# Edge loop of a graph attention layer: pairs of tiles of one block, and gathered rows added by two engines

## The chip, the cores and the metric

The kernel runs on one core of a Trainium2 chip. Its metric is the device time of one execution in microseconds. The core has five engines with instruction streams of their own: TensorE (PE; matrix products, with weight loads listed apart as PEld), VectorE (DVE), ScalarE (ACT), GpSimd (POOL) and SyncE (SP). They wait for each other through semaphores.

## The reference

```python
h = layernorm(x)                                     # 12500 nodes x 256
x_l, x_r = h @ W_l.T + b_l, h @ W_r.T + b_r          # 4 heads x 64
# 200000 edges of 8 sub-graphs, and one self loop per node with the mean attribute of its edges
s = leaky_relu(x_l[src] + x_r[dst] + e_attr @ W_e.T, 0.2)
alpha = einsum('ehc,hc->eh', s, att)
ex = exp(alpha - segment_max(alpha, dst)[dst])
out = segment_sum(ex / denom[dst] * x_l[src], dst) + bias
x = x + (h + silu(out))
# second graph, on layernorm(x): 131072 edges among the first 8192 nodes, 4 heads x 4 experts, such a
# softmax over edges again, then per node the 2 best of 4 experts, each two layers with gelu, added to x
```

The softmax over the edges of a target node needs the maximum of the scores, the sum of the exponentials and the weighted sum of the source rows, four heads each. All comes out of one pass over the edges with a running maximum.

## The kernel before

Target nodes are split into 98 blocks of 128. A first part sorts the edges by block: each block's edges fill whole tiles of 128 edges, the last one padded, and every edge's record (source, place within the block, 16 attributes, a one) is scattered by GpSimd into `records`. The node stage writes the tables `xl_table` (260 columns: 64 values and a one per head), `xr_table` and `xh_table`. Then follow the edge loop of the first graph, a last stage per pair of blocks (self loops, residual, gates' inputs), the edge loop of the second graph ("ffn" in the code), and the experts.

An edge loop goes over groups of four tiles (`GROUP`), 415 of them in the first graph and 281 in the second. `run_groups` writes eight groups out (`UNROLL`) and rolls the rest into a loop of eight groups a turn. No scheduler is at work: each engine's stream is written by hand as a `body(t, left)` for group t, and works on neighbours of t in a fixed order, so that the engines overlap. In the first graph's loop of the kernel before:

- SyncE loads a group's records (L782) and, per tile, the 128 target rows of its block from `xr_table` (L788). GpSimd gathers four times 128 source rows (L801) into one of four slots; a gather waits until the group four earlier has been aggregated. It also issues the second graph's scatter (L597) in the first 32 turns.
- VectorE makes one-hot matrices of the place within the block (L989). TensorE transposes them and the records (L821, L823), ScalarE copies them out of the banks as `ohT`, as a penalty `pen` (0 or -1e30) and as `attrT` (L928 to L931).
- The argument of the leaky relu is summed in a bank by three products of 256 columns per tile: target rows (L839), attributes (L842), gathered rows by an identity (L844). ScalarE and VectorE make the leaky relu of two tiles at a time (L938, L1002), VectorE weighs it by `att` (L1020), reduces it to 16 scores (L1030) and splits these in two bf16 halves (L1033, L1038).
- Per tile TensorE writes the masked scores: one penalty product of 512 columns (L855) and eight products of 128 columns, for four heads and two halves (L860). VectorE takes their maximum over the 128 edges (L1053), updates the block's running maximum (L1083 to L1085) and the fall of it (L1088). TensorE brings the new maximum to the edges (L871), VectorE subtracts it (L994), ScalarE takes exponentials (L943, L961) and scales the gathered rows (L951).
- TensorE aggregates each tile by two products, 260 columns of rows and 17 of attributes (L880, L884). VectorE adds each tile's sums to the block's accumulator in `arena`, four instructions that scale and add one head each, and one for the attributes (L1069, L1071).

`AGG`, `SUM` and `MASKED` are two banks each, which alternate by tile or by half of a group.

## Time and profile before

| | us |
|---|---|
| three timed runs | 13632.23, 13637.85, 13653.98 |
| median | 13637.85 |
| profiled execution | 13638.96 |
| its span, first to last instruction | 13637.0 |

| engine | busy us in the span | share |
|---|---|---|
| TensorE, products | 10071.2 | 74% |
| VectorE | 9595.1 | 70% |
| GpSimd | 5704.9 | 42% |
| ScalarE | 3810.9 | 28% |

A share of the whole span mixes stages with different limits, so the stages and single groups are read below. The busy time of one product overlaps that of the next; the distance between two starts is what a product takes in a row of such products. The clock of TensorE is shown as a share of 2.4 GHz, so that 0.50 is 1.2 GHz.

### The profile page before, as it was taken

The page shows a single profiled execution, that of the slowest core. Times are in us where ns is not written, and L with a number is a line of the kernel's source. Part 1 is how long each engine was busy: PE and PEld are TensorE (multiplying, and loading weights), DVE is VectorE, ACT ScalarE, POOL GpSimd, SP SyncE. Part 2 cuts the span into 40 slices and gives each one's busy share as a digit, 9 for nine tenths or more (in the row PEclk, how much of TensorE's full clock was granted, in tenths as well). Part 3 has the DMA queues.
Part 4 walks back from the last instruction along what each step waited for, and adds up shares of the span by engine and source line. Part 5 has one row for each costly group of instructions (what it writes and reads, how often), then busy time and mean ns, then how long its engine had stood idle before and what let it go on. Part 6 is the DMA issues. An engine that isn't in the chain of part 4 may idle for free. (4 is left out here: it accounts for less than half of the span.)

```text
span 13637.0 us, 247593 instructions
## 1 busy us (share of the span) xinstructions
PE 10071.2 (74%) x63175; PEld 8364.0 (61%) x63175; DVE 9595.1 (70%) x33927; ACT 3810.9 (28%) x12095; POOL 5704.9 (42%) x5781
## 2 busy tenths in 40 slices
PE   0000266089999999999999985359999999979999
PEld 0000022078888888888888874247777777768887
DVE  7788777088888888888888887866666666631111
ACT  0000011044555455554545542111111111112222
POOL 0477777746666666663333320013333333310000
PEclk9999866599999999999999996556666666679999
DMA  1011133123333333333333332230000000100000
GB/s 64 7 12 12 32 79 77 19 79 82 84 85 85 85 81 85 84 84 83 84 82 83 84 78 66 73 35 7 7 6 6 7 7 6 7 24 17 17 17 15
DMA packets 1057632, 662.93 MB, mean 49 GB/s; under 512 B 627178, under 2 KB 997859, under 8 KB 1056416
## 3 DMA queue, kind: packets, MB, share of 16 engines
q1 hardware_dynamic: 787182, 328.27, 9.6%
q0 software_dynamic: 203136, 264.19, 9.4%
q10 hardware_dynamic: 66610, 64.40, 1.5%
q14 instruction: 667, 5.46, 0.1%
q8 instruction: 37, 0.61, 0.0%
HBM read 556.92 MB, written 99.34 MB: 48 GB/s over the span
## 5 line engine op out<-in xcount | busy, mean ns | idle before, releaser
L801 POOL DMA_INDIRECT wide<-xl_table,rec x1660 | 1673.4, 1008 | 2496.1 <-PE bank L884 1963.1
L1053 DVE TENSOR_REDUCE tmax<-bank 128x4 f32<-128x512 f32 x2784 | 1888.7, 690 | 792.2 <-PE bank L860 661.0
L860 PE MATMUL bank<-ident_b,score_lo 128*128 128x128 bf16 x11136 | 1931.0, 252 | 0.0
L860 PE MATMUL bank<-ident_b,score_hi 128*128 128x128 bf16 x11136 | 1925.1, 252 | 0.0
L801 POOL DMA_INDIRECT wide<-gate_table,rec x1124 | 1145.9, 1019 | 1843.5 <-PE bank L880 1480.5
L533 POOL DMA_INDIRECT records<-staged_rec,staged_slot x1563 | 1681.9, 1076 | 504.8 <-issue 463.7
L839 PE MATMUL bank<-wide 128*128 128x256 f32 (+1 forms) x5568 | 1459.0, 353 | 374.2 <-DMA wide<-xl_table,rec 301.9
L951 ACT ACTIVATE wide<-wide,weight 128x65 f32<-128x65 f32 x6640 | 1685.1, 341 | 13.4
L880 PE MATMUL bank<-wide 128*128 128x260 f32 (+1 forms) x5568 | 1527.5, 369 | 136.4 <-DVE wide L1048 73.2
L1069 DVE SCALAR_TENSOR_TENSOR arena<-arena,rescale,bank 128x65 f32 x6640 | 1427.8, 275 | 252.1 <-issue 213.2
L860 PEld LDWEIGHTS bank<-ident_b,score_lo 128*128 128x128 bf16 x11136 | 1290.9, 116 | 469.8 <-issue 247.6
L855 PE MATMUL bank<-pen,ident_b 128*128 128x512 bf16 x2784 | 1264.8, 454 | 43.9 <-DVE tmax L1053 43.9
L860 PEld LDWEIGHTS bank<-ident_b,score_hi 128*128 128x128 bf16 x11136 | 1269.3, 114 | 6.4
L839 PEld LDWEIGHTS bank<-wide 128*128 128x128 f32 x5568 | 924.7, 205 | 479.0 <-issue 289.5
L597 POOL DMA_INDIRECT records<-staged_rec,staged_slot x1024 | 1025.8, 1002 | 334.0 <-issue 305.9
L465 PE MATMUL bank<-arena,ones 128*128 128x98 f32 x4 | 1.5, 469 | 1575.0 <-DVE arena L392 1575.0
L880 PEld LDWEIGHTS bank<-wide 128*128 128x128 f32 x5568 | 919.6, 208 | 277.3 <-DVE wide L1048 149.6
L842 PE MATMUL bank<-we_sb,attrT 76*128 76x256 f32 x3320 | 998.9, 382 | 0.0
L844 PE MATMUL bank<-wide,ident 128*128 128x256 f32 x3320 | 995.8, 381 | 0.0
L465 PEld LDWEIGHTS bank<-arena,ones 128*128 128x128 f32 x4 | 1.0, 310 | 1575.5 <-DVE arena L392 1329.9
L821 PE MATMUL bank<-ident,wide 128*128 128x128 f32 x2784 | 540.6, 329 | 558.8 <-DVE wide L989 421.0
L871 PEld LDWEIGHTS bank<-new_max,wide 128*128 128x128 f32 x5568 | 929.9, 244 | 24.4 <-DVE fall L1088 1.5
(224 smaller groups left out, 18298.6 us busy)
## 6 DMA issues: line engine op xcount, KB each, us to landing
wide<-xr_table SPq DMA_DIRECT2D x1660, 128.0 KB
records<-staged_rec,staged_slot POOLq DMA_INDIRECT x2587
wide<-xl_table,rec POOLq DMA_INDIRECT x1660
wide<-adst_table SPq DMA_DIRECT2D x1124, 2.0 KB
wide<-gate_table,rec POOLq DMA_INDIRECT x1124
records<-wide SPq DMA_DIRECT2D x4, 3942.5 KB, 24.5
rec<-records SPq DMA_DIRECT2D x415, 38.0 KB
xl_table<-wide ACTq DMA_DIRECT2D x49, 260.0 KB, 2.7
```

The source lines that it names most:

```text
L533: nc.gpsimd.indirect_dma_start(out=out_rows, out_offset=bass.IndirectOffsetOnAxis(ap=staged_slot[0:r, o, j:j + 1], axis=0), in_=staged_rec ...
L597: nc.gpsimd.indirect_dma_start(out=out_rows, out_offset=bass.IndirectOffsetOnAxis(ap=staged_slot[:, 0, j:j + 1], axis=0), in_=staged_rec2[ ...
L801: nc.gpsimd.indirect_dma_start(out=tab[:, o, j * g.width:(j + 1) * g.width], out_offset=None, in_=gathered[g], in_offset=bass.IndirectOffs ...
L839: last = nc.tensor.matmul(dst, ohT[:, o, j, :], trow[:, t.half, j * width:(j + 1) * width], start=True, stop=not is1)
L842: nc.tensor.matmul(dst, attrT[:, o, :], we_sb[:, j, :], start=False, stop=False)
L844: last = nc.tensor.matmul(dst, ident[:, :], row, start=False, stop=True)
L855: nc.tensor.matmul(bank[:, :].rearrange("p (h e) -> p h e", h=HEADS), ident_b[:, :], pj.unsqueeze(1).broadcast_to([P, HEADS, P]), start=Tr ...
L860: last = nc.tensor.matmul(bank[:, h * P:(h + 1) * P], half[:, t.half, c:c + 1].broadcast_to([P, P]), ident_b[:, :], start=False, stop=(h = ...
L880: last = nc.tensor.matmul(AGG[j % 2][:, 0:g.sums], oh[:, o, j, :], tab[:, o, j * g.width:j * g.width + g.sums], start=True, stop=True)
L951: last = nc.scalar.activation(row, row, ACT.Copy, scale=weight[:, j * HEADS + h:j * HEADS + h + 1])
L1053: nc.vector.tensor_reduce(tmax[:, j, :], MASKED[j % 2][:, :].rearrange("p (h e) -> p h e", h=HEADS), AX.X, ALU.max).then_inc(s.m_read, 1)
L1069: nc.vector.scalar_tensor_tensor(a[:, c], a[:, c], r, bank[:, c], ALU.mult, ALU.add)
```

## The change

The first graph's loop gets functions of its own (`sync_gnn_loop`, `pool_gnn_loop`, `tensor_gnn_loop`, `scalar_gnn_loop`, `vector_gnn_loop`); the second graph's loop does what it did.

1. Tiles 2p and 2p + 1 of a group are of one block. Each block's edges are padded to 256 instead of 128. Target rows are loaded once a pair, both tiles are aggregated into one bank by accumulating products of 277 columns (the attributes now lie behind the gathered row, where ScalarE copies them), and maximum, rescaling and accumulator are handled once a pair. Scaling and adding the sums are two VectorE instructions a pair.
2. The leaky relu is written as a linear part and a part of |s|. The linear part comes from four more columns of `xl_table` (now 264 columns) and one product with the attributes; the part of the target row is the same for all edges of a node and is left out, as it cancels in the softmax. The part of |s| is ScalarE's `Abs`, weighed and reduced as before. The constants are folded in `vector_fold`, ahead of the node stage.
3. For pair 0 TensorE adds the gathered rows by the identity as before; for pair 1 VectorE adds them to the two tiles' sums (`add_rows`).
4. The two bf16 halves of the 16 scores are transposed once (`score_transpose`), copied by VectorE (`turn`), and each head's masked product is one with a selecting matrix of 32 rows instead of two with an identity.
5. The second graph's scatter goes in chunks of 16 instead of 32, in 48 turns of the first graph's loop; the rest, 16 chunks, is issued in the last stage of the first graph (`pool_rstd`).

```diff
+PAIR = 2
+ROWS_ON_PE = (0,)
-        tiles = (edges + BLOCKS * (P - 1)) // P
+        tiles = (edges + BLOCKS * (run * P - 1)) // (run * P) * run
-G1 = Graph("gnn", 200000, 32, DIMS, HEADS * (DIMS + 1), 2 + EDGE_DIM + 1, EDGE_DIM + 1)
+G1 = Graph("gnn", 200000, 32, DIMS, HEADS + HEADS * (DIMS + 1), 2 + EDGE_DIM + 1, EDGE_DIM + 1, 2)
...
+                wait(sp, s.s_psum[1], t.g - 1)
+                for p in range(PAIR):
+                    sp.dma_start(trow[:, t.half, p * FEAT:(p + 1) * FEAT],
+                                 xr_table[bass.ds(regs[2 * p] * P, P), :]).then_inc(s.trow[t.half], 16)
...
+                pool.wait_ge(s.rec[t.rec], t.rec_uses * 16 + 16)
+                wait(pool, s.agg_psum, (t.g - (SLOTS - 1)) * PAIR)
...
+            def sums(t, p):
+                o = t.slot
+                wait(pe, s.size[p] if p in ROWS_ON_PE else s.added[p], t.g)
+                if p == 0:
+                    wait(pe, s.ohT, (t.g + 1) * 3)
+                    wait(pe, s.trow[t.half], t.half_uses * 32 + 32)
+                if p in ROWS_ON_PE:
+                    wait(pe, s.tab[o], t.uses * 64 + 64)
...
+            def score_transpose(t):
+                wait(pe, s.split, t.g + 1)
+                nc.tensor.transpose(SCORE_T, score_split[:, t.half, :], ident_b[:, :]).then_inc(s.scoreT_psum, 1)
...
+            def masked(t, j):
+                for h in range(HEADS):
+                    c = j * HEADS + h
+                    last = nc.tensor.matmul(MASKED[j % 2][:, h * P:(h + 1) * P],
+                                            select[:, c:c + 1].broadcast_to([2 * GROUP * HEADS, P]), scoreT[:, t.half, :], start=False, stop=(h == HEADS - 1))
+                last.then_inc(s.m_psum, 1)
...
+                penalty(t, 0)
+                penalty(t, 1)
+                wait(pe, s.scoreT, t.g + 1)
+                masked(t, 0)
+                masked(t, 1)
+                if left >= 1:
+                    sums(t.near(1), 1)
+                if left >= 2:
+                    transposes(t.near(2))
+                for j in (2, 3):
+                    penalty(t, j)
+                    masked(t, j)
+                if left >= 1:
+                    linear(t.near(1))
+                if not start:
+                    aggregate(t.near(-1), 0)
+                if left >= 2:
+                    sums(t.near(2), 0)
+                if not start:
+                    aggregate(t.near(-1), 1)
+                edge_max(t)
+                if left >= 1:
+                    score_transpose(t.near(1))
...
-                n.link(nc.vector.scalar_tensor_tensor(s, s, SLOPE, s, ALU.mult, ALU.max))
+                n.link(nc.vector.scalar_tensor_tensor(s, s, -1.0, s, ALU.mult, ALU.max))
...
+                n.link(nc.vector.tensor_tensor(col(24), col(24), nxl[:, o, :, 0:HEADS], ALU.add))
+                n.link(nc.vector.tensor_tensor(col(24), col(24),
+                                               banks[6 + o][:, 0:2 * HEADS].rearrange("p (t h) -> p t h", t=2),
+                                               ALU.add))
```

TensorE, from the first two tiles' masked products of a group to its third tile. L821 and L875 transpose the one-hot matrices, L823 and L876 the records. Before, a third tile follows the transposes directly:

```order
L860 MATMUL bank<-ident_b,score_hi 128x128
L860 MATMUL bank<-ident_b,score_lo 128x128
L821 MATMUL bank<-ident,wide 128x128 x4
L823 MATMUL bank<-ident,rec 76x128
L855 MATMUL bank<-pen,ident_b 128x512
L860 MATMUL bank<-ident_b,score_hi 128x128
```

After, four products of 256 columns for pair 1 of the next group stand between (L890 target rows, L892 attributes; L915 is the penalty, L922 the masked product):

```order
L915 MATMUL bank<-pen,ident_b 128x512 x2
L922 MATMUL bank<-scoreT,select 128x128 x8
L890 MATMUL bank<-wide 128x256
L892 MATMUL bank<-we_sb,attrT 128x256
L890 MATMUL bank<-wide 128x256
L892 MATMUL bank<-we_sb,attrT 128x256
L875 MATMUL bank<-ident,wide 128x128 x4
L876 MATMUL bank<-ident,rec 76x128
L915 MATMUL bank<-pen,ident_b 128x512
L922 MATMUL bank<-scoreT,select 128x128 x4
```

So these four products moved from the end of the group to the place between the second and the third tile.

TensorE at the end of a group and the start of the next. Before, the second pair's sums, the maxima to the edges, and the first tile's products:

```order
L842 MATMUL bank<-we_sb,attrT 128x256
L844 MATMUL bank<-wide,ident 128x256
L871 MATMUL bank<-new_max,wide 128x4 x4
L855 MATMUL bank<-pen,ident_b 128x512
L860 MATMUL bank<-ident_b,score_hi 128x128
```

After, with the second pair's aggregation (L942), the maxima to the edges (L933) and the transpose of the scores (L909):

```order
L896 MATMUL bank<-wide,ident 128x256
L942 MATMUL bank<-wide 128x277 x2
L933 MATMUL bank<-new_max,wide 128x4 x4
L909 MATMUL bank<-ident_b,score_split 32x128
L915 MATMUL bank<-pen,ident_b 128x512 x2
L922 MATMUL bank<-scoreT,select 128x128 x8
```

The 256-column products ahead of the maxima are gone from this place, and a transpose that waits for VectorE's scores stands in front of the next group's products.

VectorE at the end of a group and the start of the next. Before, the last accumulation (L1069, L1071), the one-hots, the shift by the maximum, and the maxima of the tiles:

```order
L1069 SCALAR_TENSOR_TENSOR arena<-arena,rescale,bank 128x65
L1071 ISA
L1071 TENSOR_TENSOR arena<-arena,bank 128x17
L989 TENSOR_TENSOR wide<-iota,rec 128x512
L771 TENSOR_LOAD gate_rows
L994 TENSOR_TENSOR shifted<-score,bank 128x16
L1053 TENSOR_REDUCE tmax<-bank 128x4 x2
```

After, the scores are reduced (L1093), joined with the linear part (L1094), split (L1095, L1096), and the transposed scores are copied (L1102) behind the one-hots (L1057):

```order
L1093 TENSOR_REDUCE score<-staged_attr 128x16
L1094 TENSOR_TENSOR score<-score,tile_base 128x16
L1095 CAST score_split<-score 128x16
L1096 TENSOR_TENSOR score_split<-score,score_split 128x16
L1125 TENSOR_TENSOR arena<-arena,bank 128x277
L1057 TENSOR_TENSOR wide<-iota,rec 128x512
L1102 COPY scoreT<-bank 32x128
L824 TENSOR_LOAD gate_rows
L1062 TENSOR_TENSOR shifted<-score,bank 128x16
L1107 TENSOR_REDUCE tmax<-bank 128x4 x4
```

The copy that TensorE needs for the next group's masked products is now VectorE's last step of a group.

## Rows read from the trace of the kernel before

**Rows 1.** Windows by stage: first graph's loop, its last stage, second graph's loop.
```profile
core 0: us, PE busy (x) PEld busy (x) DVE busy (x) ACT busy (x) POOL busy (x), PEclk, DMA share, GB/s
2740.00:8257.00 5517.00, 5071.80 (x36759) 4446.32 (x36759) 4866.66 (x18549) 2758.63 (x9490) 2703.93 (x2768) 0.98 0.31 83
8257.00:9058.00 801.00, 308.56 (x1058) 210.79 (x1058) 615.30 (x1512) 132.77 (x350) 33.79 (x49) 0.51 0.28 66
9058.00:12121.00 3063.00, 2733.18 (x18046) 2320.88 (x18047) 1987.75 (x9331) 433.50 (x1137) 1161.96 (x1125) 0.64 0.10 8
```

**Rows 2.** Timeline of GpSimd: start, duration, operation, [idle before, releaser], first graph.
```profile
7404.86 0.95 POOL L801 DMA_INDIRECT wide<-xl_table,rec  x1 [7.77 <-PE bank L884]
...
7408.87 0.95 POOL L801 DMA_INDIRECT wide<-xl_table,rec  x1 [0.30 <-issue]
7417.57 0.95 POOL L801 DMA_INDIRECT wide<-xl_table,rec  x1 [7.74 <-PE bank L884]
```

**Rows 3.** Timeline of TensorE, one plain group of the first graph.
```profile
7406.58 0.95 PE L871 MATMUL bank<-new_max,wide 128*128 128x4 f32 x8
7407.39 0.38 PE L855 MATMUL bank<-pen,ident_b 128*128 128x512 bf16 x1
7407.60 0.22 PE L860 MATMUL bank<-ident_b,score_hi 128*128 128x128 bf16 x1
...
7408.71 0.61 PE L821 MATMUL bank<-ident,wide 128*128 128x128 f32 x4
...
7409.26 0.38 PE L855 MATMUL bank<-pen,ident_b 128*128 128x512 bf16 x1
...
7412.69 0.67 PE L839 MATMUL bank<-wide 128*128 128x256 f32 x2 [0.66 <-DMA wide<-xl_table,rec]
...
7415.36 0.60 PE L880 MATMUL bank<-wide 128*128 128x260 f32 x2
...
7416.60 0.68 PE L839 MATMUL bank<-wide 128*128 128x256 f32 x2
```

**Rows 4.** Waits in 3000 to 8000 us: total us, times, longest.
```profile
PE bank L839 <- DMA wide<-xl_table,rec: 249.7, 331, 2.0
```

**Rows 5.** Timeline of VectorE, the same group.
```profile
7408.25 1.35 DVE L1053 TENSOR_REDUCE tmax<-bank 128x4 f32<-128x512 f32 x2 [0.42 <-PE bank L860]
7409.52 0.68 DVE L1002 SCALAR_TENSOR_TENSOR staged_attr<-bank,staged_attr 128x512 f32<-128x512 f32 x1
7410.12 1.35 DVE L1053 TENSOR_REDUCE tmax<-bank 128x4 f32<-128x512 f32 x2
7411.40 0.16 DVE L1083 TENSOR_SCALAR old_max<-max 128x4 f32 x1
...
7411.61 0.68 DVE L1002 SCALAR_TENSOR_TENSOR staged_attr<-bank,staged_attr 128x512 f32<-128x512 f32 x1
...
7417.24 1.22 DVE L1030 TENSOR_REDUCE score<-staged_attr 128x16 f32<-128x1024 f32 x1
7418.49 0.17 DVE L1033 CAST score_hi<-score 128x16 bf16<-128x16 f32 x1
7418.70 0.17 DVE L1038 TENSOR_TENSOR score_lo<-score,score_hi 128x16 bf16<-128x16 f32 x1
```

**Rows 6.** The loop's stop: timeline of VectorE and of TensorE, then a window.
```profile
7423.95 0.17 DVE L994 TENSOR_TENSOR shifted<-score,bank 128x16 f32<-128x16 f32 x1 [3.50 <-issue]
...
7424.27 1.09 PE L821 MATMUL bank<-ident,wide 128*128 128x128 f32 x4 [2.69 <-DVE shifted L994]
...
7427.50:7428.00 0.50, 0.50 (x7) 0.49 (x6) 0.14 (x2) 0.50 (x4) 0.00 (x0) 0.97 0.00 0
```

**Rows 7.** Second graph's loop: two windows, and TensorE's timeline within them.
```profile
9616.00:9618.00 2.00, 1.51 (x10) 1.34 (x10) 1.75 (x16) 1.02 (x2) 0.00 (x0) 1.00 0.00 0
9618.00:9620.00 2.00, 1.65 (x11) 1.32 (x11) 1.54 (x11) 0.22 (x1) 0.41 (x1) 0.72 0.00 0
...
9616.35 0.62 PE L880 MATMUL bank<-wide 128*128 128x20 f32 x4 [0.45 <-DVE wide L1048]
```

**Rows 8.** Timeline of VectorE, first instruction after the node stage's work.
```profile
2708.88 0.69 DVE L1670 CAST gate_rows<-arena 128x1024 bf16<-128x1024 f32 x1 [332.90 <-POOLq L548]
```

More of the change, by code:

```diff
@@ L41, with __init__ @@
 class Graph:
[L46 removed]
+    def __init__(self, name, edges, chunk, dims, width, words, extra, run):
         self.name, self.edges, self.chunk = name, edges, chunk
@@ new lines, in pool_gnn_loop, with gather @@
+        def pool_gnn_loop(pool):
+            g, s = G1, sig[G1]
+            def gather(t):
+                o = t.slot
+                pool.wait_ge(s.rec[t.rec], t.rec_uses * 16 + 16)
+                wait(pool, s.agg_psum, (t.g - (SLOTS - 1)) * PAIR)
+                settle(pool, s_settled)
+                for j in range(GROUP):
+                    nc.gpsimd.indirect_dma_start(
+                        out=tab[:, o, j * g.row:j * g.row + g.width], out_offset=None, in_=xl_table,
+                        in_offset=bass.IndirectOffsetOnAxis(ap=rec[:, t.rec, j * g.words:j * g.words + 1], axis=0)
+                    ).then_inc(s.tab[o], 16)
+            run_all(pool, g.groups, gather, lambda k, o: pool_scatter2(pool, k, o), SCATTER2_RUNS)
@@ L890, in body @@
                 masked(t, (0, 1))
-                if is1:
-                    if left >= 2:
-                        transposes(t.near(2))
-                    masked(t, (2, 3))
-                else:
-                    if not start:
-                        edge_max(t.near(-1))
-                    masked(t, (2, 3))
-                    if left >= 2:
-                        transposes(t.near(2))
+                if not start:
+                    edge_max(t.near(-1))
+                masked(t, (2, 3))
+                if left >= 2:
+                    transposes(t.near(2))
                 if not start:
@@ L963, in body @@
             def body(t, left):
-                if left >= 1 and is1:
-                    relus(t.near(1))
                 if not (isinstance(t.g, int) and t.g == 0):
@@ L1116, in maxima_and_scores @@
                 falls(t)
-                if more and is1:
-                    total(u)
-                    split(u)
                 add(3)
-            ACC_LINKS = 0 if is1 else GROUP
-            SCORE_LINKS = 2 if is1 else 1
+            ACC_LINKS = GROUP
+            SCORE_LINKS = 1
             PER = SCORE_LINKS + ACC_LINKS + GROUP
@@ L1133, in body @@
                     before_regs, regs = list(r8)[:GROUP], list(r8)[GROUP:]
-                if is1 and not start:
-                    shift(t.near(-1))
                 tile_max(t, (0, 1))
-                if not is1 and not start:
+                if not start:
                     shift(t.near(-1))
```

529 lines of the change are left out of this document (386 added, 143 removed).

## The prediction, made before the changed kernel had run

> **What bounds the kernel now.** I read the windows by stage first. The edge loop of the first graph fills 5517 of the 13637 us of the span, TensorE busy for 92% of it and VectorE for 88%, at a granted clock of 0.98 [rows 1]. It handles 415 groups of four tiles, so a group costs 13.29 us. That mean hides a rhythm: the gathers of two successive groups start 12.71 us apart, at 7404.86 and 7417.57 [rows 2], but once in eight groups, at the end of the rolled loop, VectorE stands for 3.50 us with nothing to wait for, and the next group starts late [rows 6]. So 12.71 is a plain group and 0.58 is each group's share of the stop.
>
> Two chains fit the 12.71. One is the gathers: the last aggregation ends just before 7416.74, GpSimd starts 0.83 later, the four gathers take from 7404.86 until TensorE may go on at 7412.69 (7.83) [rows 2, 3], then the six products of two tiles take 2.67 and the two aggregations 1.38 (one pair is 1.24 from 7415.36 to 7416.60, the other is 0.14 longer). Sum 12.71. Over 5000 us, 376 groups, the waits name that landing 331 times [rows 4]. The other is VectorE, whose only idle time in this group is 0.42 us [rows 5]: it needs 12.3 us. Freeing one chain would buy 0.4 us.
>
> **More groups.** Tiles now come in pairs of one block, so each block is padded to 256 edges. (200000 + 98 x 255) / 256, cut off, is 878 pairs, 1756 tiles, 439 groups against 415. Every group must become 5.5% cheaper before anything is gained: the break-even is (5517 - 20) / 439 = 12.52 us, the 20 being the last stage's cost (below).
>
> **TensorE per group.** It loses 16 of 32 masked products at 0.056 us (two tiles take 1.32 us, the first penalty product 0.21 of its 0.66) [rows 3]; two of twelve 256-column products at 0.445; and the four 17-column ones, 0.14 each. It gains one 16-column product and one small transpose. New sum: transposes 0.55, ten products 4.45, four penalties 0.84, sixteen masked 0.90, four aggregations of 277 columns 1.92 (an estimate, 2.67 / 6 by 277 / 256), products with the maxima 0.81, the two small ones 0.3: 9.8 us. Alone it would be a gain of 439 x (12.71 - 9.8). It is not alone.
>
> **VectorE per group and the new cycle.** The scores now leave VectorE last (L1102), after the one-hots. TensorE then does, in this order (the order excerpts): masked products of two tiles 0.45, four 256-column products 1.78, transposes 0.55, penalty and masked products of the third tile 0.43. That is 3.21 us, and about 0.35 for the two hand-overs (the transposes at 7424.27 start 0.15 after the shift of 7423.95 has ended [rows 6]; the 0.2 until a maximum starts is an estimate). VectorE's third maximum starts at 3.56 us; its first two fill only 1.27, so it idles. From there on it has, with durations from [rows 5] as distances of starts:
> - two maxima 1.27; the added rows, two halves of the weighing and the one-hots, 512 elements each at 0.60: 2.40;
> - the reduction 1.25 and three short linked steps at 0.21: 1.88;
> - old sums scaled (260) and new ones added (277), twice each. No such row exists; bounds are 0.17 (a short step's own duration) and 0.60 (512 elements). I interpolate to 0.35: 1.40;
> - two triples for the maxima 0.42, three steps at 0.08, the copy of the transposed scores 0.20;
> - waits for an earlier step's end, about four of 0.1: 0.4.
>
> That is 8.2 us, and the cycle is 3.56 + 8.2 = 11.8. ScalarE is busy for 2759 of 5517 us [rows 1], and two new copies and a size a group leave it well under 11.8. Without anything else a group is 11.8 + 0.58 = 12.38, the loop 5435.
>
> **The clock.** On this timetable TensorE ends the second aggregation at about 8.6 us, does 0.8 of 4-column products, waits 1.3 for the split scores, does a tiny transpose and two penalties (0.42), waits 0.5, does the masked products, and starts long products again at 12.4. So in some 3.8 us of each group it streams few columns. The loop before has only the 0.81 of 4-column products and the 0.66 wait, apart from each other, and is granted 0.98. The edge loop of the second graph has such a stretch in each group: 20- and 4-column products with waits such as 0.45. There the clock is 1.00 in 9616 to 9618, 0.72 on average in the next 2 us, so it falls within them, and is 0.64 over the stage [rows 1, 7]: it goes to 1.2 GHz behind that stretch though no single wait is long. Here it should fall likewise. After the loop's stop the four transposes of 7424.27 take 1.09 instead of 0.61, and the clock is back at 7427.5: some 3.3 us at 1.2 GHz [rows 3, 6], which costs 1.7 us of TensorE's work. The fall comes just when masked products, sums and transposes are on VectorE's path. Bounds per group: 0 (clock as before) and 3.2 (the 3.21 us path wholly at half speed). I take 1.5, a fall of that length in nine groups of ten, since the second graph's mean of 0.64 lies near the low level's 0.50.
>
> The Trainium skill, "TensorE: Matmul & The Clock Gate", section "HAM oscillation — how this bites in real kernels", puts the fall down to idle gaps of TensorE, longer than either wait of 1.3 and 0.5 here. By that rule the clock would hold and the loop take 5435; the rows of the second graph speak against it.
>
> **The sum.** Group 11.8 + 0.58 + 1.5 = 13.88; 439 of them 6093 instead of 5517: +576. The last stage of the first graph gets two linked steps of 0.21 in each of 49 pairs of blocks on its VectorE path: +20. The 256 scatters moved there are hidden on GpSimd: at most six a pair at 1.34 (a third of 7404.86 to 7408.87 [rows 2]), 8 us of a pair's 16 (801 / 49 [rows 1]). The attention's folding in front of the node stage is hidden by the first graph's scatter, behind which VectorE waits 333 us until 2708.88 [rows 8]; if that cover were gone it would cost about 10. The scatter of the second graph spread over 48 instead of 32 turns has GpSimd at 4 + 2 instructions a group, 8.0 us of 13.9: nothing. 13639 (this execution; the median is 13638) + 576 + 20 = **14235 us**.
>
> **Rivals.**
> A, the forecast: as above, 14235. For it: the 3.8 us stretch and [rows 7]. Against it: penalties sit in the middle of the stretch.
> B, the clock holds: cycle 11.8, total 13639 - 5517 + 5435 + 20 = 13577, faster by 0.45%. Its place is the stretch around L909 and L915; it decides if the clock costs less than 12.52 - 12.38 = 0.14 us a group.
> C, the gathers still set the pace: 0.83 + 7.83 + 2.67 + 0.96 (two aggregations) = 12.29, with the stop 12.87, total 13639 - 5517 + 5650 + 20 = 13792. For it: the slot rule is as before, a gather waits for the group four earlier. Against it: target rows are now loaded once a pair and at another time, so the gathers should land sooner; two target loads fewer is half of their bytes. The Trainium skill, "DMA: Bandwidth & Descriptors", section "Anatomy of one DMA — SWDGE (gpsimd) path", has about 2 us fixed for one such transfer, where [rows 2, 3] show 3.82 from the last gather's start to TensorE's; by the page the chain would be near 11.7 and set nothing.
> D, VectorE never waits for the third tile's products (TensorE runs far enough ahead): 8.2 + 1.27 + 0.08 = 9.6, with the stop 10.2, total 12610. Against it: the scores are written last, so TensorE cannot run ahead.
>
> **Chances.** A 0.58; B 0.26; C 0.10; D 0.06. A is slower; B, with 0.4 us of error in VectorE's list, is 0.16 faster, 0.05 within, 0.05 slower; C is 0.09 slower, 0.01 within; D faster. About 0.2% is what a measurement of this kernel can tell from no change. Faster 0.22, same 0.06, slower 0.72. The range goes from just under B, 13560, to 14700, which is A with 2.55 us a group lost to the clock (439 x 1.05 more); D and the clock's full bound of 3.2 are left out.
>
> **What would show it.** Right: a plain group of 13 to 14 us; a granted clock of 0.82 to 0.92 over the loop, with drops near the end of each group's aggregations; VectorE idle at L1107 for 1.5 to 4 us a group, released by L922; TensorE's waits at L909 and L922 on VectorE; no wait for the gathers. Wrong: a clock of 0.97 or more (B); TensorE waiting at L890 or L896 for gathered rows in most groups (C); maxima without idle time before them (D); a VectorE list off by over 0.5 us; the loop's stop much longer or shorter than 4.6 us in eight groups.

## The result, and the profile after

| | us |
|---|---|
| changed kernel, median of four runs | 14341.62 (14332.80 to 14347.98) |
| before, median of four runs | 13643.76 (13632.23 to 13653.98) |
| ratio, 95% interval | 1.0511 (1.0493 to 1.053) |
| profiled execution of the changed kernel, its span | 14346.4, 14344.8 |

The change costs 5.1%. The forecast was 14235; the time lies 107 us above it and within the range. The windows by stage of the changed kernel answer to [rows 1]: first graph's loop, its last stage, second graph's loop.

```profile
2740.00:8957.00 6217.00, 5555.60 (x28095) 4146.84 (x28096) 4155.72 (x11852) 2943.85 (x10537) 2509.16 (x2656) 0.86 0.23 60
8957.00:9760.00 803.00, 317.08 (x1118) 243.94 (x1117) 609.34 (x1493) 122.64 (x298) 332.47 (x362) 0.50 0.30 67
9760.00:12760.00 3000.00, 2704.18 (x17950) 2297.84 (x17948) 1956.43 (x9283) 425.01 (x1121) 1184.41 (x1117) 0.64 0.09 6
```

The loop takes 6217 us where it took 5517. The granted clock went from 0.98 to 0.86, inside the 0.82 to 0.92 of the forecast. VectorE has 711 us less to do and the loop is 700 longer, so the time is in waits. I take the start of the shift by the maxima (L1062, before L994) as a group's mark. From the first to the last of them in the loop, groups are 14.12 us apart, before 13.33: that is 666 of the 707 us between the two profiled executions. From the loop's last shift to the second graph's first one it is 817.4 us instead of 799.0, and the second graph's loop took 24 us longer, although nothing in it changed. That loop's groups were 10.41 to 10.61 us in the kernels below, so 24 us lies within what that loop differs by from run to run; no run says why.

The waits in 3000 to 8000 us, 357 groups (columns: total us, times, longest), answer to [rows 4]:

```profile
DVE tmax L1107 <- PE bank L922: 996.6, 614, 4.9
PE bank L890 <- DMA wide<-xl_table,rec: 203.6, 162, 2.7
PE bank L909 <- DVE score_split L1096: 170.8, 163, 1.5
PE bank L922 <- DVE scoreT L1102: 59.1, 187, 0.3
```

VectorE stands 2.8 us a group in front of its maxima, released by the masked scores: forecast. TensorE waits at L909 and L922 for VectorE: forecast. In 162 of 357 groups it waits for the gathered rows: this was forecast not to happen. These are mostly other groups than the 163 with the wait at L909; only 19 groups have both, and 306 have one of the two.

TensorE's timeline, the end of one group and the start of the next:

```profile
6136.98 1.10 PE L942 MATMUL bank<-wide 128*128 128x277 f32 x4
6137.91 0.95 PE L933 MATMUL bank<-new_max,wide 128*128 128x4 f32 x8
6140.17 0.23 PE L909 MATMUL bank<-ident_b,score_split 128*32 128x128 bf16 x1 [1.31 <-DVE score_split L1096]
6140.34 0.61 PE L915 MATMUL bank<-pen,ident_b 128*128 128x512 bf16 x2
6141.27 0.73 PE L922 MATMUL bank<-scoreT,select 32*128 32x128 bf16 x8 [0.32 <-DVE scoreT L1102]
6141.93 1.22 PE L890 MATMUL bank<-wide 128*128 128x256 f32 x2
6142.94 1.06 PE L892 MATMUL bank<-we_sb,attrT 76*128 76x256 f32 x2
```

This is the stretch of the forecast, part by part: 0.8 of four-column products, 1.3 of waiting, transpose and two penalties, another wait, masked scores. It begins at 6137.91 and the long products begin 4.0 us later. Two products of 256 columns then take 1.06 us; at full clock they take 0.60 (6003.05 below has the same line). The clock has fallen behind the stretch.

GpSimd and TensorE around a group in which the gathers end last:

```profile
6007.17 0.98 POOL L860 DMA_INDIRECT wide<-xl_table,rec  x1 [5.48 <-PE bank L942]
...
6011.00 0.95 POOL L860 DMA_INDIRECT wide<-xl_table,rec  x1 [0.30 <-issue]
...
6021.55 1.08 POOL L860 DMA_INDIRECT wide<-xl_table,rec  x1 [7.00 <-PE bank L942]
```

```profile
6002.52 0.69 PE L890 MATMUL bank<-wide 128*128 128x256 f32 x2 [0.74 <-ACT attrT L992]
6003.05 0.60 PE L892 MATMUL bank<-we_sb,attrT 76*128 76x256 f32 x2
...
6006.15 0.95 PE L933 MATMUL bank<-new_max,wide 128*128 128x4 f32 x8
...
6015.24 1.10 PE L890 MATMUL bank<-wide 128*128 128x256 f32 x2 [0.86 <-DMA wide<-xl_table,rec]
6016.14 1.06 PE L892 MATMUL bank<-we_sb,attrT 76*128 76x256 f32 x2
...
6020.53 0.95 PE L933 MATMUL bank<-new_max,wide 128*128 128x4 f32 x8
```

From the first gather to TensorE it is 8.07 us, sums and second aggregation take 5.29, and 1.02 later the next group's gather starts: 14.38, the whole distance of the two groups' gathers. The sums ran partly at 1.2 GHz; at full clock, in the group before, sums and aggregation are 3.63 (6002.52 to 6006.15), and the chain would be 12.7. This group is one of the late ones. By the trace's landing events, over 426 groups of the loop, the last landing comes 7.27 us behind the first gather's start in the median (6.59 at the tenth, 7.69 at the ninetieth percent), and TensorE starts 0.14 later; the usual chain is then 7.4 + 3.63 + 1.02, some 12.1 at full clock.

VectorE, one group:

```profile
6008.48 0.20 DVE L1102 COPY scoreT<-bank 32x128 bf16<-32x128 bf16 x1
...
6012.41 1.34 DVE L1107 TENSOR_REDUCE tmax<-bank 128x4 f32<-128x512 f32 x2 [1.95 <-PE bank L922]
...
6020.73 0.45 DVE L1125 TENSOR_TENSOR arena<-arena,bank 128x277 f32 x1 [0.89 <-PE bank L942]
...
6021.69 0.20 DVE L1102 COPY scoreT<-bank 32x128 bf16<-32x128 bf16 x1
```

From the end of the copy to the third maximum: 3.73. From there to the end of the next copy: 9.48, 0.89 of it a wait, so a list of 8.6. Together 12.3 at full clock. Two chains of nearly one length, 12.1 (12.7 where a landing is late) and 12.3, and over both of them the clock: the experiments had to tell these three apart.

### The profile page after: what moved, and what is told of

Read it like the earlier page. It is cut to its first block and busy times, and to the rows that moved or that the text cites. A ratio compares the mean times of both kernels' runs of the same rounds, so it can differ in the third digit from the quotient of the medians.

```text
span 14344.8 us, 214253 instructions
## 1 busy us (share of the span) xinstructions
PE 10645.8 (74%) x55120; PEld 8187.7 (57%) x55120; DVE 8873.9 (62%) x27212; ACT 3987.5 (28%) x13135; POOL 5845.3 (41%) x5973
## 5 line engine op out<-in xcount | busy, mean ns | idle before, releaser
L890 PE MATMUL bank<-wide 128*128 128x256 f32 x3512 | 1396.7, 487 | 339.3 <-DMA wide<-xl_table,rec 308.3
L892 PE MATMUL bank<-we_sb,attrT 76*128 76x256 f32 x3512 | 1303.2, 459 | 0.0
L890 PEld LDWEIGHTS bank<-wide 128*128 128x128 f32 x3512 | 755.7, 233 | 611.4 <-issue 311.1
L942 PE MATMUL bank<-wide 128*128 128x277 f32 x3512 | 1084.0, 434 | 1.7 <-ACT wide L1017 1.7
L1274 PE MATMUL bank<-ident_b,score_lo 128*128 128x128 bf16 x4496 | 990.6, 297 | 0.0
L1274 PE MATMUL bank<-ident_b,score_hi 128*128 128x128 bf16 x4496 | 984.8, 295 | 0.0
L892 PEld LDWEIGHTS bank<-we_sb,attrT 76*128 76x128 f32 x3512 | 839.0, 239 | 168.6
L1274 PEld LDWEIGHTS bank<-ident_b,score_lo 128*128 128x128 bf16 x4496 | 630.3, 140 | 261.7 <-issue 226.5
L942 PEld LDWEIGHTS bank<-wide 128*128 128x128 f32 x3512 | 687.4, 206 | 126.8 <-issue 2.5
L1876 PE MATMUL bank<-arena,wide 128*128 (+1 forms) x3136 | 722.5, 382 | 0.0
L922 PEld LDWEIGHTS bank<-scoreT,select 32*128 32x128 bf16 x7024 | 408.5, 96 | 547.2 <-DVE scoreT L1102 274.4
```

Of the source, the lines that this page charges most:

```text
L890: nc.tensor.matmul(dst, ohT[:, o, j, :], trow[:, t.half, p * FEAT:(p + 1) * FEAT], start=True, stop=False)
L892: last = nc.tensor.matmul(dst, attrT[:, o, :], we_sb[:, j, :], start=False, stop=p not in ROWS_ON_PE)
L942: last = nc.tensor.matmul(AGG[p][:, 0:g.acc], oh[:, o, j, :], tab[:, o, j * g.row + HEADS:(j + 1) * g.row], start=(j % 2 == 0), stop=(j % ...
L1274: last = nc.tensor.matmul(bank[:, h * P:(h + 1) * P], half[:, t.half, c:c + 1].broadcast_to([P, P]), ident_b[:, :], start=False, stop=(h = ...
L1876: last = nc.tensor.matmul(banks[c][:, 0:2 * P].rearrange("p (t n) -> p t n", t=2), w1_sb[:, e, r, c * P:(c + 1) * P], z[:, :, r * P:(r + 1 ...
```

## The experiments

The loop of each kernel in one table. Each ratio is to the kernel before as timed beside it (medians of 13612 to 13644 us). "Group" is the mean distance of the shifts, "plain" the median distance, "clock" the granted clock in 3000 to 8000 us; for late_release_turn, whose loop ends at 7874, this takes in a piece of the last stage, and over its loop alone the clock is 0.95.

| kernel | us, median | ratio to before (95%) | group | plain | clock |
|---|---|---|---|---|---|
| before | | 1 | 13.33 | | 0.99 |
| changed | 14341.6 | 1.0511 (1.0493 to 1.0530) | 14.12 | 14.00 | 0.87 |
| pairs_before | 13999.7 | 1.0272 (1.0253 to 1.0290) | 13.43 | | 0.99 |
| fill | 13722.3 | 1.0063 (1.0041 to 1.0084) | 12.71 | 12.41 | 1.00 |
| control | 14450.6 | 1.0602 (1.0584 to 1.0621) | 14.26 | 13.71 | 0.98 |
| release | 14348.4 | 1.0530 (1.0511 to 1.0550) | 14.14 | 13.96 | 0.85 |
| turn | 14107.0 | 1.0323 (1.0273 to 1.0372) | 13.63 | 13.64 | 0.89 |
| rows_pe | 14604.8 | 1.0726 (1.0708 to 1.0744) | 14.83 | 14.43 | 0.86 |
| rows_dve | 14410.0 | 1.0584 (1.0566 to 1.0602) | 14.35 | 14.23 | 0.81 |
| late | 13688.2 | 1.0041 (1.0028 to 1.0053) | 12.66 | 11.51 | 0.94 |
| late_fill | 13746.9 | 1.0080 (1.0063 to 1.0097) | 12.80 | 11.75 | 0.95 |
| late_fill_release | 13549.3 | 0.9933 (0.9917 to 0.9950) | 12.33 | 11.57 | 0.96 |
| late_release_turn | 13256.5 | 0.9741 (0.9725 to 0.9757) | 11.66 | 10.71 | 0.94 |
| late_release_turn_fill | 13456.9 | 0.9884 (0.9868 to 0.9901) | 12.13 | 11.13 | 0.94 |

### Only more groups: pairs_before

```diff
-        tiles = (edges + BLOCKS * (P - 1)) // P
+        tiles = (edges + BLOCKS * (run * P - 1)) // (run * P) * run
```

> The kernel before, with one thing of the change alone: each block's edges are padded to 256 instead of 128, so that the first graph's loop has 439 groups instead of 415. Nothing else of the loop differs.
> My step (a group costs the same 13.29 us whatever it holds): 13638 + 24 x 13.29 = 13957 us, 13930 to 13980.
> Rival (groups of padding are cheaper, or the sorting gains from fewer kinds of blocks): under 13900.

13999.7 against 13624.6 of the kernel before beside it: +375, 56 more than my step has. 24 groups at 13.33 are 320; the rest of the loop's growth is 0.1 us on each of 439 groups, for which I have no row. More than half of the change's 707 us is therefore the padding alone, and the other edits together cost some 330 rather than bringing the 375 back.

### The clock: fill and control

```diff
+            def fill(count):
+                for _ in range(count):
+                    nc.tensor.matmul(OHT[:, 0:P], ident[:, :], ident[:, :], start=True, stop=True)
...
                 penalty(t, 1)
+                fill(2)
                 wait(pe, s.scoreT, t.g + 1)
...
                 edge_max(t)
+                fill(5)
                 if left >= 1:
                     score_transpose(t.near(1))
```

> The changed kernel, with seven more products per group on TensorE that nobody reads: identity by identity, 128 columns of 32 bits, about 0.22 us each at full clock. Two stand after the four-column products and ahead of the scores' transpose's wait, and five behind it, in the wait for the copied scores (exact places in the diff). They add work to TensorE and nothing to any other engine.
> Theory 1 (the clock falls behind the stretch in which TensorE streams few columns, and that costs the time over 12.15 us a group, the median of groups without a moment at 1.2 GHz): the granted clock in the first graph's loop goes from 0.86 to 0.94 or more, a group from 14.15 to 12.6 to 13.3 us, the whole kernel to 13660 to 13970 us although TensorE has 1.5 us more work per group.
> Rival (the clock is a by-product; the cycle is set by VectorE's list and its waits): no gain, 14340 us or up to 14900 if the added products push the masked ones back.

```diff
                 if left >= 2:
                     sums(t.near(2), 0)
+                fill(7)
                 if not start:
                     aggregate(t.near(-1), 1)
```

> The same seven unread products per group as in the run before, but all of them in a place where TensorE already streams long products back to back: behind the sums of pair 0 two groups ahead, ahead of the second aggregation.
> Theory 1 (what counts is where few columns stream): the stretch behind the second aggregation is as empty as in the changed kernel, so the clock falls as before (0.84 to 0.90), and 1.5 us more of work lie ahead of the aggregation: the same or slower, 14300 to 14900 us.
> Rival (it is the sum of TensorE's work per group that keeps the clock up, wherever it stands): about the time of the run before it.
> Rival (the clock is a by-product): no faster than 14340.

The window of 3000 to 8000 us of the changed kernel, of fill and of control (columns as in [rows 1]):

```profile
3000.00:8000.00 5000.00, 4501.86 (x22868) 3361.84 (x22867) 3382.52 (x9642) 2396.07 (x8579) 2144.96 (x2279) 0.87 0.23 61
```

```profile
3000.00:8000.00 5000.00, 4892.50 (x30810) 3938.63 (x30809) 3752.14 (x10665) 2655.25 (x9481) 2281.62 (x2458) 1.00 0.25 67
```

```profile
3000.00:8000.00 5000.00, 4508.21 (x27772) 3533.23 (x27772) 3369.36 (x9617) 2358.96 (x8544) 2152.29 (x2271) 0.98 0.22 60
```

One row of the waits in this window, of control:

```profile
PE bank L890 <- DMA wide<-xl_table,rec: 421.1, 314, 3.2
```

Fill (as the diff has it, five of the seven stand ahead of the scores' transpose and two ahead of the wait for the copied scores): TensorE has 1.5 us more to do in every group, and the kernel is some 610 us faster. The clock is at 1.00, and the 298 falls of the clock that the trace of the changed kernel has in this loop have become 4. Theory 1 holds, and the rival that calls the clock a by-product is out. The gain is 14.12 - 12.71 = 1.41 us a group, net of what the added products themselves cost. Not all of it need be the clock: TensorE's waits for gathered rows are gone too (7 left in this window), and the median last landing comes 6.63 us behind the first gather's start instead of 7.27. But release, below, takes these waits away alone and gains nothing.

Control has the clock back too, 0.98, where theory 1 said 0.84 to 0.90. The first rival was right on the clock and wrong on the time, since control gained nothing; 14451 lies within theory 1's range and above the 14340 of the by-product rival. But control did not hold the quiet stretch as it was. GpSimd and TensorE:

```profile
5994.60 1.08 POOL L860 DMA_INDIRECT wide<-xl_table,rec  x1 [6.32 <-PE bank L947]
...
6009.25 1.08 POOL L860 DMA_INDIRECT wide<-xl_table,rec  x1 [7.16 <-PE bank L947]
```

```profile
6003.03 0.69 PE L890 MATMUL bank<-wide 128*128 128x256 f32 x2 [0.74 <-ACT attrT L998]
...
6005.72 1.72 PE L914 MATMUL bank<-ident 128*128 128x128 f32 x14
...
6008.22 0.95 PE L938 MATMUL bank<-new_max,wide 128*128 128x4 f32 x8
6009.10 0.23 PE L909 MATMUL bank<-ident_b,score_split 128*32 128x128 bf16 x1
...
6010.35 0.70 PE L890 MATMUL bank<-wide 128*128 128x256 f32 x2
```

The added products delay TensorE, so that the scores are there when it asks for them: both waits of the stretch are gone from the whole window, and from 6008.22 to the long products at 6010.35 it is 2.13 us, where the stretch of 6137.91 had 4.0. (In the changed kernel it is 2.1 to 4.0, by what a group waits for.) In fill the stretch is as long, 3.95 in the median, but filled. So the two runs agree with theory 1, a long quiet stretch brings the clock down, and do not separate the place of the added work from its amount.

8.43 from the first gather to the sums, 5.19 for sums, added products (1.56) and aggregation, 1.03 to the next gather: 14.65, the whole distance. The added products stand on the gathers' chain. With this kernel's median landing of 7.42 for the 8.43 of the group above, that chain is 7.42 + 0.14 + 5.19 + 1.03 = 13.8, and a plain group is 13.71; TensorE waits for gathered rows in 314 of 356 groups. Rival C's chain exists, and without the 1.56 it is 12.2, about as long as VectorE's 12.3: control won back the clock and spent it there.

### The gathers' release

```diff
-                wait(pool, s.agg_psum, (t.g - (SLOTS - 1)) * PAIR)
+                wait(pool, s.agg_psum, (t.g - (SLOTS - 1)) * PAIR - 1)
                 settle(pool, s_settled)
                 for j in range(GROUP):
+                    if j == 2:
+                        wait(pool, s.agg_psum, (t.g - (SLOTS - 1)) * PAIR)
+                        settle(pool, s_settled)
```

> The changed kernel, but gathers 0 and 1 of a group wait only for the first pair's aggregation of the group four earlier (the slot's first two tiles are free then), gathers 2 and 3 for the second pair's, as before. This lets a group's gathers start some 2 us earlier.
> Theory 2 (the transfers are late for pair 0's sums: TensorE waits for them in 162 of 357 groups, 0.57 us a group on the mean, and 127 of 299 falls of the clock lie there): waits for gathered rows at the target rows' product all but vanish, falls of the clock are fewer (0.88 to 0.93 granted), the kernel takes 13950 to 14200 us.
> Rival (the gathers only follow a loop that VectorE and TensorE's clock have made slow): the waits vanish but the time stays within 14300 to 14360, since the wait moves to VectorE's scores.

The waits for gathered rows are gone from the list, and the time is the same to 7 us: the rival. TensorE and VectorE in this kernel (L912 is the transpose of the scores, L925 the masked products, L1105 the copy):

```profile
6004.81 0.23 PE L912 MATMUL bank<-ident_b,score_split 128*32 128x128 bf16 x1 [1.23 <-DVE score_split L1099]
...
6005.91 0.62 PE L925 MATMUL bank<-scoreT,select 32*128 32x128 bf16 x8 [0.33 <-DVE scoreT L1105]
...
6007.53 1.06 PE L893 MATMUL bank<-wide 128*128 128x256 f32 x2
```

```profile
6005.65 0.20 DVE L1105 COPY scoreT<-bank 32x128 bf16<-32x128 bf16 x1
...
6011.26 1.34 DVE L1110 TENSOR_REDUCE tmax<-bank 128x4 f32<-128x512 f32 x2 [3.63 <-PE bank L925]
```

Most groups now look like the forecast: wait, few columns, a fall of the clock. The path from the copy to the third maximum takes 5.41 here instead of 3.73. Of 314 falls 279 lie within 2 us behind the copy. In the changed kernel these were 171 of 298, and another 121 lay 6 to 9 us behind it, where TensorE waits for gathers. Taking one cause of waits away moved the falls to the other.

### VectorE's copy earlier: turn

```diff
-                if left >= 3:
-                    onehots(t.near(3))
                 if left >= 1:
                     turn(u)
+                if left >= 3:
+                    onehots(t.near(3))
```

> The changed kernel with one move on VectorE: the copy of the transposed scores stands ahead of the one-hot matrices, 0.6 us earlier in the group, so that TensorE's wait between the transpose of the scores and the masked products is shorter. The shift by the maxima stays where it was.
> Theory 1 (this copy is on the cycle): up to 0.6 us a group less, and a shorter stretch of few columns, so the clock a little higher: 13900 to 14150 us.
> Rival (the time goes with the clock in steps: either a group loses half speed or not, and 0.6 us of shorter stretch doesn't change that): 14200 to 14340 us, the clock within 0.02 of 0.86.

14107, with its four runs from 13998 to 14139: theory 1's range. A group is 0.49 us shorter, for 0.60 taken off the path. The clock rose by 0.02 only, as the rival had it, but that is not nothing: the loop has 1352 us at 1.2 GHz instead of 1696, and half of the difference is 0.39 us a group. How much of the 0.49 is the shorter path and how much the clock, this run does not tell.

### Which engine adds the gathered rows: rows_pe, rows_dve

```diff
-ROWS_ON_PE = (0,)
+ROWS_ON_PE = (0, 1)
```

> The changed kernel with the gathered rows of both pairs added by TensorE: two more products of 256 columns a group (0.87 us), no addition by VectorE (0.60 less).
> Theory 1 (the cycle runs over pair 1's sums, which stand ahead of the third tile's masked scores): TensorE's 0.87 lies on the path to the third maximum, VectorE's 0.60 is taken off the list behind it, so a plain group is 0.3 longer at full clock; the longer row of long products may lift the clock a little: between 14200 and 14500 us.
> Rival (VectorE's work sets the cycle, not the path over TensorE): 0.60 less a group, 14080 us or less.

```diff
-ROWS_ON_PE = (0,)
+ROWS_ON_PE = ()
```

> The changed kernel with the gathered rows of both pairs added by VectorE: two products of 256 columns less a group on TensorE, one addition of 512 elements (0.60 us) more on VectorE.
> Theory 1: TensorE's sums of pair 0 no longer wait for gathered rows (0.57 us a group in the changed kernel, and the clock's falls behind that wait go with it), but VectorE's list, which is on the cycle, grows by 0.60, and TensorE streams 0.87 us less of long products, so the clock falls below 0.86: 14300 to 14700 us.
> Rival (TensorE's wait for gathered rows and what it does to the clock is the larger part of the loss): the clock rises to 0.90 or more and the kernel takes under 14200 us.

rows_pe, 14605, is slower than even theory 1's bound of 14500. TensorE's sums of pair 1 and the transposes behind them:

```profile
6003.98 1.14 PE L890 MATMUL bank<-wide 128*128 128x256 f32 x2
...
6008.37 0.60 PE L875 MATMUL bank<-ident,wide 128*128 128x128 f32 x4
```

Six products stand here for four, and they take 4.39 us. That is the usual value, the median over the groups is 4.38; the changed kernel's four take 1.84 at full clock, 3.57 where the clock is down, 2.63 in the median. The added 0.87 was priced at full clock, but lies where the clock is down. rows_dve, 14410, is theory 1: TensorE no longer waits for gathers, yet the clock is 0.81 and a group 14.35. So the changed kernel's split, one pair each, is the best of the three in this order of the work. It doesn't save the change, since it puts 1.78 us of sums in front of VectorE's third maximum.

### The third maximum freed: late

```diff
                 masked(t, 1)
-                if left >= 1:
-                    sums(t.near(1), 1)
                 if left >= 2:
                     transposes(t.near(2))
                 for j in (2, 3):
                     penalty(t, j)
                     masked(t, j)
                 if left >= 1:
+                    sums(t.near(1), 1)
```

and on VectorE `add_rows(u, 1)` moves behind `maximum(t, regs, 1)`.

> The changed kernel with one move: TensorE writes the masked scores of the third and fourth tile ahead of the four 256-column products of pair 1, so that VectorE's third maximum no longer waits for these; VectorE adds the gathered rows of pair 1 after the maxima. Nothing is added or removed.
> Theory 1 (the path from the copied scores to the third maximum, 3.56 us in my list, is on the cycle, and the clock on top): the third maximum comes 1.8 us earlier, VectorE's idle time at the maxima falls from 2.8 us a group to under 1, the plain group from 14.0 to 12.2 to 13.0 us, the kernel to 13550 to 13900 us. Since TensorE has the same work in a shorter group, the clock rises above 0.86.
> Rival (the cycle is the gathers', 12.29 us in rival C of the prediction): the maxima come earlier but the group stays above 13.3, and TensorE's wait for gathered rows grows beyond 0.6 us a group.

13688, 650 us less than the changed kernel from one move that adds and removes nothing; the kernel is within the expected range, the plain group of 11.5 below it. Its waits in 3000 to 8000 us, 399 groups:

```profile
PE bank L890 <- DMA wide<-xl_table,rec: 258.2, 350, 4.2
DVE tmax L1107 <- PE bank L922: 159.2, 498, 1.2
```

The idle time before the maxima went from 2.8 to 0.4 us a group, the clock from 0.87 to 0.94. TensorE waits for gathers in 350 of 399 groups: they are now the bound, as its rival said, but at a plain 11.5 us instead of over 13.3. GpSimd and TensorE:

```profile
6005.27 1.07 POOL L860 DMA_INDIRECT wide<-xl_table,rec  x1 [3.79 <-PE bank L942]
...
6009.17 0.95 POOL L860 DMA_INDIRECT wide<-xl_table,rec  x1 [0.30 <-issue]
```

```profile
6004.23 0.95 PE L933 MATMUL bank<-new_max,wide 128*128 128x4 f32 x8
...
6012.03 0.70 PE L890 MATMUL bank<-wide 128*128 128x256 f32 x2 [0.57 <-DMA wide<-xl_table,rec]
```

From the first gather to TensorE it is 6.76 us here, 8.07 in the changed kernel; the fourth gather's landing takes 2.86 instead of 4.24. With 1.04 and 3.61 (6000.62 to 6004.23) this chain is 11.4. SyncE issues the two loads of target rows (256 KB) at 6010.48, 1.3 us behind the start of the fourth gather; in the changed kernel at 6011.46, 0.46 behind it. That the loads hold the gather up fits every trace: in the changed kernel the last landing comes 3.51 us behind the fourth gather's start in the 261 groups whose loads are issued at most 1.0 us after that start, and 2.80 in the 165 whose loads come later; in control, where all loads come by then, it is 3.50, in late, where all but one come later, 2.81. So a part of late's gain may come by the gathers, whose last landing is at 6.73 in the median instead of 7.27. No run moved the loads alone.

### The moves together: late_fill, late_fill_release, late_release_turn, late_release_turn_fill

These combine the diffs above; the first two have `fill(1)` behind the penalties and `fill(3)` behind the products with the maxima, where fill has 2 and 5; the last has `fill(1)` in both places.

> The move of the run called late (third and fourth tile's masked scores ahead of pair 1's sums) together with four of the seven unread products, 0.22 us each, in TensorE's two waits: three behind the four-column products, one ahead of the wait for the copied scores.
> With seven of them and without the move the clock was 1.00, a plain group 12.41 us, and TensorE nearly without a wait in it.
> Theory 1: TensorE has 10.7 us of work a group, VectorE about 8.5 + 1.3 + 1 = 10.8: a plain group of 11.0 to 11.5 us if nothing else binds, 13100 to 13350 us in all.
> Rival (the gathers, which wait for the second pair's aggregation of the group four earlier, set 12.29 us in rival C): a plain group of 12.0 to 12.5 us, TensorE waiting for gathered rows in most groups, 13450 to 13700 us in all.

> As the run before it, and gathers 0 and 1 of a group wait only for the first pair's aggregation of the group four earlier (as in the run called release, which alone gained nothing).
> Theory 1 with rival C true: the gathers' chain is shortened by some 2 us, a plain group of 11.0 to 11.5 us, 13100 to 13350 us, clearly below the run before it.
> If the gathers' chain does not bind at full clock: the same as the run before it, within 0.3%.

> Three moves together, nothing added: the third and fourth tile's masked scores ahead of pair 1's sums (late), gathers 0 and 1 released by the first pair's aggregation (release), the copy of the transposed scores ahead of the one-hots (turn).
> Theory 1: late gave 12.66 us a group, with TensorE's wait for gathered rows in 282 of 322 groups; the release takes that away, the earlier copy takes about 0.5 off VectorE's idle time. A plain group of 10.8 to 11.4, mean 11.6 to 12.2 with the stop of the loop, if the clock stays above 0.93: 13200 to 13480 us.
> Rival (without unread products the clock falls as it did in the run called release, to 0.85): 13600 us or more.

> The same three moves, and two unread products of 0.22 us a group: one behind the four-column products, one ahead of the wait for the copied scores, instead of the four in the run that took 13549 us, where VectorE waited 0.34 us a group for the transposed scores behind three of them.
> Theory 1: a plain group of 10.8 to 11.3 us and a clock of 0.96 or more: 13150 to 13400 us, a little below the run without them if the clock fell there.
> Rival (VectorE's list and TensorE's work both are near 11.4 by now, so that moves gain nothing more): 13500 to 13560.

Three of these four, those with added products, missed their theory's bounds. late_fill, 13747, is above both of its theories and slower than late. In late_fill_release, 13549 and below late_fill by 198 us, VectorE waits for the transposed scores behind the three products (3000 to 7000 us, 323 groups), in late_release_turn_fill behind one (328 groups), and in late_release_turn, with none, for 0.08 us of a group:

```profile
DVE scoreT L1112 <- PE bank L912: 124.4, 323, 0.7
```

```profile
DVE scoreT L1112 <- PE bank L912: 172.3, 328, 0.8
```

```profile
DVE scoreT L1105 <- PE bank L912: 28.1, 85, 0.5
```

With the three moves and no such product the kernel takes 13256 us, 2.6% less than before and some 7.5% less than the changed kernel. Its window, and VectorE's timeline (L1065 the shift, L1110 the maxima):

```profile
3000.00:8000.00 5000.00, 4696.82 (x26835) 3632.11 (x26833) 4147.48 (x11496) 2758.44 (x10061) 2408.93 (x2586) 0.94 0.28 72
```

```profile
6000.25 0.17 DVE L1065 TENSOR_TENSOR shifted<-score,bank 128x16 f32<-128x16 f32 x1
6000.38 1.29 DVE L1110 TENSOR_REDUCE tmax<-bank 128x4 f32<-128x512 f32 x2
6001.89 1.34 DVE L1110 TENSOR_REDUCE tmax<-bank 128x4 f32<-128x512 f32 x2 [0.22 <-PE bank L925]
...
6010.96 0.17 DVE L1065 TENSOR_TENSOR shifted<-score,bank 128x16 f32<-128x16 f32 x1
```

VectorE now hardly waits; a plain group, 10.71, is its own list. So in this order of work the clock needs no filling: 0.95 over the loop without, 0.94 with two added products, which only cost 0.4 us of a plain group. What is left is the loop's stop: by place in the turn of eight, six groups take 10.7 to 11.0 us, the last two 13.7 and 15.1. That is 7.4 us a turn, 0.9 of the 11.66.

## Why the prediction was right or wrong, point by point

**More groups.** 24 groups more were the first term, and pairs_before shows it: +375, where 24 x 13.29 is 319. Right in kind, short by 56.

**VectorE's path.** Measured 3.73 and 8.6 in the group above, for the forecast 3.56 and 8.2. The twelve masked products on the path take 0.54 and 0.33 us, where 0.056 each would be 0.67 together: 0.2 more. In the list the waits for an earlier step's end are 0.15, not 0.1. The list was off by under 0.5. The mechanism, the copied scores as VectorE's last step and four long products ahead of the third tile, is shown by late: with them moved away, VectorE's wait fell from 2.8 to 0.4 us a group, more than the 0.5 by which the gathers land sooner there.

**The clock.** The stretch came as described, and the clock fell behind it. Its price was undersized: 1.5 a group, from falls of 3.3 us in nine groups of ten. The trace has 298 falls in 438 groups, fewer, but of 5.7 us each: 1696 us at 1.2 GHz in the loop, 3.9 us a group, and half of it is lost work, 1.9. The groups without a moment at 1.2 GHz (132 of 438) have a median of 12.15, the mean over all is 14.12: 2.0. The term missed a second place, the wait for gathers. Rival B, the clock that holds, did not come; the Trainium skill's rule for it ("TensorE: Matmul & The Clock Gate", section "HAM oscillation — how this bites in real kernels", which puts the fall down to gaps of TensorE longer than any wait of this stretch) is not borne out: the rows from 6137.91 on show a fall behind waits of 1.31 and 0.32. Fill comes nearest to B, at 13722 with 1.5 us of added products a group; what the changed kernel takes at full clock without them was not measured.

**The step that failed: "no wait for the gathers".** I gave rival C 12.29 at full clock and argued that gathers should land sooner, since half of the target rows' bytes are gone. They do: the last landing comes 7.27 us behind the first gather's start in the median, before 7.76. But the waits came all the same, in 162 of 357 groups. The chain, 12.1 at full clock, is as long as VectorE's, and the step priced it at full clock and at one length: with the sums at 1.2 GHz its 3.63 becomes 5.29, a late landing adds up to 0.8, and the group at 6007.17 has 14.38. Control shows the chain binding, late shows it binding next, release shows that relieving it alone brings nothing. The fixed share of some 2 us for such a transfer that the prediction cites from the Trainium skill, "DMA: Bandwidth & Descriptors", section "Anatomy of one DMA — SWDGE (gpsimd) path", is below every median here, 2.8 to 3.8 from the fourth gather's start to its landing; and with 2.0 for 3.82 the chain of 12.29 would be 10.5, an estimate, not the 11.7 worked out there. I treated A and C as alternatives, though both chains were within 0.5 us of each other, and a loop in which either may be late waits more often than one with a single bound.

**The loop's stop.** Forecast 0.58 a group. In the changed kernel the seventh group of a turn takes 17.0 us but the eighth 10.6, the others 13.8 to 14.0: on the mean nothing is lost. In a loop that waits anyway, the stop is used up by the waits. In late_release_turn, where VectorE doesn't wait, it costs 0.9.

**The sum.** 11.8 + 0.58 + 1.5 = 13.88 was forecast, 12.15 + 0 + 2.0 was measured. The stop, counted too high, covered two thirds of what path and clock were short; that the total came within 107 us is luck to that extent.

**The rest.** The last stage of the first graph: +20 forecast, +18 measured, from shift to shift. The folding ahead of the node stage: VectorE's wait for the scatter went from 333 us to 277, and the loop's first product starts at 2740.4, before at 2740.6, so that it is hidden. The spread scatter shows in no wait of TensorE's or VectorE's.

## What to carry to other kernels

Order by who waits: ahead of a product that another engine waits for, nothing should stand that can come behind it. Here four long products in the wrong place cost 650 us. Where two chains are within some per cent of each other, relieve both before judging either: release alone brought nothing, and on top of late_fill it brought 198 us. And look into the trace of a control before reading it: here the added work also removed the waits that it was meant to leave alone. Count a change of granularity in work units first: 5.8% more groups were over half of the loss.

## What the runs showed of the hardware that I had not expected

- Seven products that nobody reads made the changed kernel 4% faster (14342 to 13722), with the clock at 1.00. The same seven in a dense place gave 0.98; there the quiet stretch had shrunk to 2.13 us. In a version without avoidable waits two such products cost 200 us.
- The clock fell at two kinds of places: behind the stretch of few columns (6137.91), and behind a wait of 0.86 us with long products on both sides of it (6015.24).
- Masked products with 32 rows come 0.07 to 0.08 us apart, those with 128 rows 0.056 [rows 3].
- Four gathers of 128 rows needed 6.76 to 8.07 us until TensorE could go on, with the same bytes. The last landing came 3.5 us behind the fourth gather's start where 256 KB of other loads were issued by then or up to 1.0 us later, and 2.8 where they came later.
